# A graph-attention and expert kernel: one branch per group of blocks, with the softmax steps of the next group inside it

## The chip, the cores and the metric

One core of a Trainium2 chip runs the whole program. The metric is the device time of one launch in microseconds (us). The kernel before took 1065.63 us, the median of three runs (1064.85 to 1068.41).

## The reference

All in float32. N = 3125 nodes with 256 features, 50000 edges sorted by target, 8 heads, 8 experts.

```python
# layer 1: graph attention on n = layernorm(x)
h = (n @ W).reshape(N, H, C)
e = leaky_relu(a_src[src] + a_dst[dst], 0.2)      # a_src, a_dst: h against att_src, att_dst
e = exp(e - segment_max(e, dst)[dst])
alpha = e / (segment_sum(e, dst)[dst] + 1e-16)
x = x + segment_sum(h[src] * alpha[:, :, None], dst, N).mean(axis=1) + bias
# layer 2: on tokens = layernorm(x), out = tokens at first
probs = softmax(tokens @ router_w.T)              # the two largest, scaled to a sum of 1
out = out + weight * (gelu(tokens @ w1[e] + b1[e]) @ w2[e] + b2[e])      # for both experts
x = x + out
```

## The kernel before

The kernel has four stages: scores of the nodes and the tables that steer the rest; the edges; the projection with W and the router; and the experts. The change touches the edge stage, and a few setup instructions ahead of it.

**Blocks, quads, groups.** The 50000 edges are cut into 392 blocks of 128 in order of target. Four blocks are a quad. The blocks are worked on in ten groups (`GROUP_PLAN`, line 30): groups 0 to 5 have 48 blocks (12 quads), groups 6 to 8 have 32 (8 quads), group 9 has 8 (2 quads). The target nodes are cut into homes of 32 nodes, 100 in all, numbered from the other end; the first groups pass through many homes each (group 0 some 21, group 4 some 11), the last ones through few.

**POOL** (GpSimd) issues one gather per block (`gather`, line 693; the instruction is on line 698): it brings the rows of the block's sources from `node_table` into `rows`, a ring of 96 slots. From group 2 on, ahead of each quad's gathers it waits on `block_done` for the products of the block that had the slot 96 blocks before. Between two groups comes `far_blocks` (line 701), which waits on `alpha_ready` of the group two before (for groups 2 to 7) and then, for each run of `ITER` = 16 blocks, reads the flag `far`. With these inputs no run is far, so nothing else happens in it.

**DVE** (VectorE) makes the softmax. For each group, in this order (the loop on line 1700): `flags` (line 1560: where in the sorted line a new target begins, then on line 1577 `hot`, the one-hot places of the group's edges), `scores` (line 1582: it waits for the group's gathers, `got`, adds the two scores, and releases `e_ready`), `local_softmax` (line 1595, from `eT_done` on; releases `pieces_ready`), `join_pieces` (line 1617, from `pieces_done` on, softmax over the pieces of targets cut by chunk ends; releases `fac_ready`), `weigh` (line 1641, from `fac_done` on; releases `alpha_scan`), `rescale` (line 1662: it waits until all products of the groups before are done, and then scales the one open sum on line 1672; releases `rescaled`), `take_alpha` (line 1675), `spreads` (line 1688: one instruction on line 1694 for each quad, the one-hot places times alpha; the ring `spread` holds 8 quads, so from the ninth quad on each waits for the products of the quad eight before). In the last group `rescale` comes after `spreads`.

**PE** (TensorE) does the four steps of the next group's softmax between the products: `turn_scores` (three, two or one transposes, line 985), `gather_pieces` (line 990), `return_pieces` (lines 995 and 996), `turn_alpha` (line 1001). Each waits for DVE and DVE waits for each. The products of a block are two matmuls (four records in the trace, so a quad has 16) on line 932, into a ring of three homes in PSUM; ahead of a block PE waits on `acc_free` for its home. `group` (line 1006) waits for `rescaled` and then calls `blocks` (line 936) for stretches of quads. Each call of `blocks` reads `far` and has a branch of its own: products with fixed slots on one side, a loop over blocks for far runs on the other. A group of 12 quads is cut at each 16 blocks and at each step, and is five calls; groups 6 to 8 are four, four and five calls. Groups 0 to 3 are a loop of two turns (line 1029), the others are written out. The steps come after these quads (turn, pieces, factors, alphas):

```python
group(..., GB, 0, (5, 9, 12, 12))                      # groups 0 to 3
steps_of = {WHOLE - 2: (5, 9, 12, 12), WHOLE - 1: (6, 9, 11, 12), WHOLE: (2, 5, 8, 8), WHOLE + 1: (3, 6, 8, 8),
            WHOLE + 2: (3, 5, 7, 8)}                   # WHOLE = 6
```

**ACT** (ScalarE) takes each finished home out of PSUM (line 1214), clears it (lines 1218 and 1220, which releases `acc_free`) and stores it. A home that is open across a group's start waits for that group's `rescaled`.

After group 9 PE starts the projection (line 1053), whose first nodes SP loads once the products of group 8 are done (line 574).

Of the kernel before, what the change touches and what calls it, by code (L numbers as in the profile page):

```python
# [6 lines left out]
I32 = mybir.dt.int32  # L7
U8 = mybir.dt.uint8
ALU = mybir.AluOpType
# [22 lines left out]
ITER = 16  # L32
# [30 lines left out]
def gat_moe_kernel(nc, x, src, dst, W, att_src, att_dst, gnn_bias, router_w, w1, b1, w2, b2, out):  # L63
# [24 lines left out]
    ITERS = -(-NB // ITER)  # L88
# [5 lines left out]
    assert all(kb * ch == SHORT for kb, ch in GROUP_PLAN[WHOLE:-1]) and SHORT % ITER == 0 and SHORT == SPREAD_RING * QUAD  # L94
    assert all(first_of[g] % ROOM + first_of[g + 1] - first_of[g] <= ROOM for g in range(GROUPS))
    assert SLOTS * H <= 512 and GB % ITER == 0 and TILES % UNROLL == 0 and NS % ACC_RING == 1
# [31 lines left out]
    with ExitStack() as ctx:  # L128
# [139 lines left out]
        far_f = sb("far_f", [1, 2, ITERS])  # L268
        far = sb("far", [1, ITERS], I32)
        far_sum = sb("far_sum", [1, ITERS + 1])  # L270
        far_before = sb("far_before", [1, ITERS + 1], I32)
# [359 lines left out]
        def _(pool):  # L631
# [69 lines left out]
            def far_blocks(g):  # L701
                pool.wait_ge(alpha_ready, g + 1)
                for i in range(first_of[g] // ITER, -(-first_of[g + 1] // ITER)):
                    is_far = pool.value_load(far[0:1, i:i + 1], min_val=0, max_val=2 * NS)
                    with pool.If(is_far > 0):
                        before_i = pool.value_load(far_before[0:1, i:i + 1], min_val=0, max_val=NB)
                        with pool.Fori(0, min(ITER, NB - i * ITER) // 2) as s:
                            for j in range(2):
                                b = i * ITER + 2 * s + j
                                n_far = before_i + 2 * s + j  # L710
                                pool.wait_ge(far_done, n_far + 1)
                                pool.tensor_copy(far_rows[:, j, :].unsqueeze(1),
                                                 rows[:, bass.ds(i * ITER % ROOM + 2 * s + j, 1), 0:D])\
                                    .then_inc(far_rows_ready, 1)
                                more = pool.value_load(extras[0:1, bass.ds(b, 1)], min_val=0, max_val=NS)
                                before = pool.value_load(extra_before[0:1, bass.ds(b, 1)], min_val=0, max_val=NB + NS)
                                at = pool.value_load(home[0:1, bass.ds(b, 1)], min_val=0, max_val=NS - 1)
                                with pool.If(more > 0):
                                    with pool.Fori(0, more) as d:
                                        n = before + d  # L720
                                        pool.wait_ge(extra_done, n + 1)
                                        pool.wait_ge(extra_ready, n + 1)
                                        to = pool.snap((at + d) % NS)
                                        pool.tensor_tensor(extra_rel[:, :], dst_far[:, bass.ds(b, 1)],
                                                           home_at[0:BLK, bass.ds(to, 1)], ALU.subtract)\
                                            .then_inc(extra_rel_ready, 1)
                                        pool.wait_ge(extra_rel_ready, n + 1)
                                        pool.tensor_tensor(extra_hot[:, 0, :], ids[0:BLK, :],
                                                           extra_rel[:, 0:1].to_broadcast([BLK, HOME]),
                                                           ALU.subtract).then_inc(extra_rel_ready2, 1)  # L730
                                        pool.wait_ge(extra_rel_ready2, n + 1)
                                        pool.sem_inc(pool_mark, 1)
                                        pool.tensor_single_scalar(extra_hot[:, 0, :], extra_hot[:, 0, :], 0.0,
                                                                  op=ALU.is_equal).then_inc(extra_hot_ready, 1)
                                        pool.wait_ge(extra_hot_ready, n + 1)
                                        pool.tensor_tensor(
                                            extra[:, bass.ds(n % 2, 1), :].rearrange("p o (d h) -> p o d h", h=H),
                                            extra_hot[:, :, :].unsqueeze(3).to_broadcast([BLK, 1, HOME, H]),
                                            alpha[:, bass.ds(b, 1), :].unsqueeze(2).to_broadcast([BLK, 1, HOME, H]),
                                            ALU.mult).then_inc(extra_ready, 1)  # L740
# [107 lines left out]
        def _(pe):  # L848
# [87 lines left out]
            def blocks(it, slot, parity, quads):  # L936

                is_far = pe.value_load(far[0:1, bass.ds(it, 1)], min_val=0, max_val=2 * NS)
                with pe.If(is_far < 1):
                    for q in quads:  # L940
                        word = pe.value_load(words[0:1, bass.ds(it * (ITER // QUAD) + q, 1)], min_val=0, max_val=2 ** 31 - 1)
                        at_homes = pe.value_load(home_words[0:1, bass.ds(it * (ITER // QUAD) + q, 1)], min_val=0, max_val=2 ** 31 - 1)
                        mid = pe.snap((at_homes // 256) % 128 + 1)
                        last = pe.snap((at_homes // 256 ** 3) % 128 + 1)
                        pe.wait_ge(spread_ready, it * (ITER // QUAD) + (q + 1))
                        for s in range(QUAD):
                            if s == 0:
                                pe.wait_ge(acc_free, mid)
                            elif s == QUAD // 2:
                                pe.wait_ge(acc_free, last)  # L950
                            at = nc.s_assert_within(
                                (word // 256 ** s) % 128, 0, MAX_PLACE,
                                skip_runtime_bounds_check_because="a byte of places is 32 * (home % 3) + less than 16")
                            add_block(at, rows[:, slot + q * QUAD + s, :], spread[:, parity * ITER + q * QUAD + s, :])\
                                .then_inc(block_done, 1)
                with pe.Else():
                    before_it = pe.value_load(far_before[0:1, bass.ds(it, 1)], min_val=0, max_val=NB)
                    with pe.Fori(quads[0] * QUAD // 2, (quads[-1] + 1) * QUAD // 2) as s:
                        for e in range(2):
# [46 lines left out]
            def group(g, it, slot, parity, size, nxt, steps):  # L1006
# [3 lines left out]
                for i in range(-(-size // ITER)):  # L1010
                    last = min(size // QUAD, (i + 1) * per_iter)
                    cuts = sorted({i * per_iter, last} | {n for n in steps if i * per_iter < n < last})
                    for q0, q1 in zip(cuts, cuts[1:]):
                        blocks(it + i, slot + i * ITER, (parity + i) % 2, range(q0 - i * per_iter, q1 - i * per_iter))
                        if q1 == turn:
                            turn_scores(g + 1, kb_of(nxt))
# [1015 lines left out]
```

## Time and profile before

| | us |
|---|---|
| median of three runs | 1065.63 (1064.85 to 1068.41) |
| the profiled execution: its time | 1067.17 |
| its span, first to last instruction | 1065.4 |
| DVE's first spread | 197.1 |
| scores of group 5 start | 490.09 |
| products of group 9 end, projection begins | 688.86 |

The profiled execution is 1.8 us longer than its span, and 1.5 us above the median of the runs. Engines in the rows: PE is TensorE's matmul, PEld its weight load, DVE is VectorE, ACT ScalarE, POOL GpSimd, SP the DMA queue's engine. A row of the timeline gives the start, the length, the engine, the line, the operation, its operands and how many were merged; in brackets the idle time of the engine before it and what ended that. "issue" is time in which an engine waited for nothing that the profile shows.

### The profile page before, as it was taken

Reading aid. Unit: us, or ns where it says so; the run is one execution under the profiler, and the core shown is the slowest. Engines: PE = TensorE matmul, PEld = TensorE weight load, DVE = VectorE, ACT = ScalarE, POOL = GpSimd, SP = SyncE. Lnnn points to the kernel's source line nnn. Section 1 sums busy time; section 2 is a strip of 40 time slices with the busy share of each in tenths; the row PEclk is TensorE's granted clock in tenths of the full one; section 3 lists DMA queues with packets and bytes.
Section 4 is the critical chain, followed back from the end, with each engine's and each line's share of the span. In section 5 each row is a group of like instructions: output and inputs, shape, how many; then the busy total and the mean of one; then the engine's idle time right before and its main releaser. Section 6 shows DMA issues by size and latency. Waiting matters only on the chain.

```text
span 1065.4 us, 16957 instructions
## 1 busy us (share of the span) xinstructions
PE 711.7 (67%) x3746; PEld 633.7 (59%) x3747; DVE 691.0 (65%) x1934; ACT 358.8 (34%) x831; POOL 674.4 (63%) x705
## 2 busy tenths in 40 slices
PE   4981020456564665664766676699999997778884
PEld 3980010345554555664665575688888886668784
DVE  6898138545575655865777787547868877734552
ACT  3720021336553554342232110123322223345553
POOL 5787787777777777777777730353246255656665
PEclk9555555758787897786898888899999998889998
DMA  9634054668776776665565435298886652556663
GB/s 349 201 73 106 8 128 110 181 200 260 224 224 213 213 243 211 182 200 149 179 191 148 137 89 204 64 395 314 322 314 227 246 174 86 126 90 108 100 108 44
DMA packets 97130, 190.13 MB, mean 178 GB/s; under 512 B 24755, under 2 KB 54910, under 8 KB 95912
## 3 DMA queue, kind: packets, MB, share of 16 engines
q0 software_dynamic: 31680, 70.52, 27.4%
q1 hardware_dynamic: 50364, 72.93, 20.4%
q10 hardware_dynamic: 14960, 45.16, 11.1%
q8 instruction: 60, 0.98, 0.4%
q14 instruction: 66, 0.54, 0.2%
HBM read 124.74 MB, written 64.74 MB: 178 GB/s over the span
## 4 chain that ended last, share of the span: by engine, by line
PE 30%; POOL 20%; issue 16%; DVE 11%; DMA 10%; ACTq 6%; ACT 4%; POOLq 2%; SPq 1%; DVEq 1%
PE banks L932 14%; POOL ring L698 13%; PE banks L1053 12%; DMA out<-ring 6%; ACTq L1200 6%; POOL arena L690 2%; POOL starts_table L752 2%; ACT banks L1218 2%; DMA ring<-node_table,idx 2%; DVE arena L1694 2%; ACT arena L1214 1%; PE banks L1128 1%; ACT banks L1220 1%; DMA arena<-in_src 1%; PE banks L1073 1%
## 5 line engine op out<-in xcount | busy, mean ns | idle before, releaser
L698 POOL DMA_INDIRECT ring<-node_table,idx x392 | 411.6, 1050 | 122.0 <-issue 115.6
L932 PE MATMUL banks<-arena,ring 128*128 128x160 f32 x1568 | 290.2, 351 | 136.3 <-issue 72.1
L932 PEld LDWEIGHTS banks<-arena,ring 128*128 128x128 f32 x1568 | 269.6, 229 | 156.9 <-issue 156.7
L1214 ACT COPY arena<-banks 128x400 f32<-128x400 f32 x200 | 88.3, 492 | 263.9 <-PE banks L932 136.9
L810 POOL DMA_INDIRECT out<-ring x56 | 88.6, 1582 | 53.2 <-DMA out<-ring 33.6
L1053 PE MATMUL banks<-ring 128*128 128x256 f32 x544 | 120.5, 381 | 0.0
L1053 PEld LDWEIGHTS banks<-ring 128*128 128x128 f32 x544 | 102.5, 190 | 13.4
L1694 DVE TENSOR_TENSOR arena<-hot,arena 128x640 f32<-128x640 f32 x98 | 75.1, 822 | 50.6 <-PE banks L932 50.3
L1218 ACT COPY banks<-zeros 128x400 f32<-128x400 f32 x100 | 49.5, 495 | 87.6 <-ACT arena L1214 60.7
L1112 PEld LDWEIGHTS banks<-ring 128*128 128x128 f32 x448 | 64.1, 209 | 11.3 <-DVE ring L1922 7.8
L1112 PE MATMUL banks<-ring 128*128 128x128 f32 x448 | 65.8, 295 | 5.8 <-DVE ring L1922 5.8
L1128 PE MATMUL banks<-arena,ring 128*128 x224 | 65.9, 421 | 4.2 <-issue 4.1
L1946 DVE SCALAR_TENSOR_TENSOR ring<-banks,job_w,ring 128x256 f32<-128x256 f32 x56 | 27.1, 484 | 59.3 <-PE banks L1128 56.0
L798 POOL DMA_INDIRECT slot_table<-arena,slots x50 | 53.9, 1077 | 14.5 <-issue 13.7
L1053 PE MATMUL banks<-ring,arena 128*128 128x256 f32 x256 | 58.7, 389 | 0.0
L793 POOL COPY arena<-tags 128x3 f32<-128x3 f32 x25 | 3.6, 196 | 85.2 <-DVEq L1840 85.2
L1053 PEld LDWEIGHTS banks<-ring,arena 128*128 128x128 f32 x256 | 49.4, 195 | 6.9
L1128 PEld LDWEIGHTS banks<-arena,ring 128*128 128x128 f32 x224 | 41.7, 207 | 12.1 <-issue 7.8
L1220 ACT COPY banks<-zeros 128x400 f32<-128x400 f32 x100 | 48.8, 488 | 0.0
L886 PEld LDWEIGHTS banks<-va,ring 128*128 128x128 f32 x200 | 43.8, 333 | 0.4 <-DVE va L1362 0.4
L1250 ACT COPY ring<-banks 128x256 f32<-128x256 f32 x56 | 20.8, 373 | 69.0 <-PE banks L1100 67.8
L886 PE MATMUL banks<-va,ring 128*128 128x8 f32 x200 | 42.9, 355 | 0.3 <-DVE va L1362 0.3
(387 smaller groups left out, 1094.9 us busy)
## 6 DMA issues: line engine op xcount, KB each, us to landing
agg_table<-arena ACTq DMA_DIRECT2D x100, 400.0 KB, 3.4
ring<-agg_table SPq DMA_DIRECT2D x25, 1600.0 KB, 8.3
ring<-slot_table SPq DMA_DIRECT2D x56, 130.0 KB, 2.5
ring<-node_table,idx POOLq DMA_INDIRECT x392, 2.9
ring<-in_x SPq DMA_DIRECT2D x8, 640.0 KB, 14.5
arena<-in_L_ffn_w SPq DMA_DIRECT2D x16, 256.0 KB, 8.7
node_table<-ring SPq DMA_DIRECT2D x5, 640.0 KB, 5.3
ring<-in_L_gnn_W ACTq DMA_DIRECT2D x1, 2048.0 KB, 9.3
```

Source lines behind the costliest of these rows:

```text
L698: pool.indirect_dma_start(rows[:, b % ROOM, :], None, node_table, bass.IndirectOffsetOnAxis(idx[:, b:b + 1], 0)).then_inc(got[got_of(g)], 16)
L810: pool.indirect_dma_start(out, bass.IndirectOffsetOnAxis(xs[j % XS_RING][:, D:D + 1].bitcast(I32), 0), ybuf[j % Y_RING], None, bounds_chec ...
L886: m = pe.matmul(bank[a][:, t * H:(t + 1) * H], xT[:, t, k * P:(k + 1) * P], va[:, k, a * H:(a + 1) * H], start=(k == 0), stop=(k == 1))
L932: m = pe.matmul(columns[:, k, bass.ds(at * (UNIT * H), SPREAD * H)], lhs[:, k * P:(k + 1) * P], weights, start=False, stop=True, skip_grou ...
L1053: m = pe.matmul(bank[proj_bank(t)][:, 0:D], aggt[t % AGG_RING][:, k * H + h, :], W_sb[:, k, h * C:(h + 1) * C], start=(k == 0 and h == 0), ...
L1112: m = pe.matmul(h_bank[j % 2][:, f * P:(f + 1) * P], w1_now[j % 2][:, k, f * P:(f + 1) * P], xsT[j % 2][:, k, :], start=(k == 0), stop=(k ...
L1128: m = pe.matmul(y_bank[j % 2][:, 0:D], h_sb[j % 2][:, f, :], w2_sb[:, bass.ds(e, 1), f, :].rearrange("p e n -> p (e n)"), start=(f == 0), ...
L1200: return [act.value_load(row[0:1, v:v + 1], min_val=low, max_val=high) for row, low, high in ((blocks_to, 1, NB + 1), (extras_to, 2, NB + ...
L1214: act.copy(stage[j][:, k * SLOTS * H:(k + 1) * SLOTS * H], views[k]).then_inc(drained, 1)
L1218: act.copy(views[0], zeros[:, 0:1].to_broadcast([P, SLOTS * H]))
L1220: act.copy(views[1], zeros[:, 0:1].to_broadcast([P, SLOTS * H])).then_inc(acc_free, 1)
L1694: dve.tensor_tensor(spread[:, s:s + QUAD, :].rearrange("p s (d h) -> p s d h", h=H), hot[:, q * QUAD:(q + 1) * QUAD, :].unsqueeze(3).to_br ...
```

## The change

PE's `group` has one branch for all its quads, and the four steps of the next group's softmax stand inside it, after fixed quads: (3, 6, 9, 10) in groups 0 to 5 and (2, 4, 6, 8) in groups 6 to 8. The wait for `rescaled` stands inside the branch, behind the reads of the first quad's places. The flag `far` is one per group instead of one per 16 blocks. DVE makes flags and scores of the next group after the first eight quads of spreads, then spreads the rest, and then makes `hot` of the next group in a function of its own, `windows`. The last group is a call of `group` as well.

```diff
-            def blocks(it, slot, parity, quads):
-
-                is_far = pe.value_load(far[0:1, bass.ds(it, 1)], min_val=0, max_val=2 * NS)
+            def group(g, quad, slot, ring, size, nxt, steps):
+
+                turn, pieces, factors, alphas = steps
+
+                def softmax_step(done):
+                    if done == turn:
+                        turn_scores(g + 1, kb_of(nxt))
+                    if done == pieces:
+                        gather_pieces(g + 1, chunks_of(nxt))
+                    if done == factors:
+                        return_pieces(g + 1)
+                    if done == alphas:
+                        turn_alpha(g + 1, kb_of(nxt))
+
+                is_far = pe.value_load(far[0:1, bass.ds(g, 1)], min_val=0, max_val=2 * NS)
                 with pe.If(is_far < 1):
-                    for q in quads:
+                    for q in range(size // QUAD):
...
+                        if q == 0:
+                            pe.wait_ge(rescaled, g + 1)
+                        pe.wait_ge(spread_ready, quad + (q + 1))
...
+                        softmax_step(q + 1)
                 with pe.Else():
+                    before_g = pe.value_load(far_before[0:1, bass.ds(g, 1)], min_val=0, max_val=NB)
+                    cuts = sorted({0, size // QUAD} | {n for n in steps if n})
                     for q0, q1 in zip(cuts, cuts[1:]):
-                        blocks(it + i, slot + i * ITER, (parity + i) % 2, range(q0 - i * per_iter, q1 - i * per_iter))
-                        if q1 == turn:
...
+                        with pe.Fori(q0 * QUAD // 2, q1 * QUAD // 2) as s:
...
+                        softmax_step(q1)
...
-                    group(2 * pair + j, pair * (2 * per_group) + j * per_group, j * GB, (j * per_group) % 2, GB, 0, (5, 9, 12, 12))
-            steps_of = {WHOLE - 2: (5, 9, 12, 12), WHOLE - 1: (6, 9, 11, 12), WHOLE: (2, 5, 8, 8), WHOLE + 1: (3, 6, 8, 8),
-                        WHOLE + 2: (3, 5, 7, 8)}
-            for g in range(WHOLE - 2, GROUPS - 1):
-                group(g, first_of[g] // ITER, first_of[g] % ROOM, first_of[g] // ITER % 2, blocks_of(g), g + 1, steps_of[g])
-            pe.drain().then_inc(whole_done, 1)
-            pe.wait_ge(rescaled, GROUPS)
-            blocks(first_of[GROUPS - 1] // ITER, first_of[GROUPS - 1] % ROOM, first_of[GROUPS - 1] // ITER % 2, range(LAST_BLOCKS // QUAD))
+                    group(2 * pair + j, pair * (2 * per_group) + j * per_group, j * GB, j * per_group % SPREAD_RING, GB, 0, (3, 6, 9, 10))
+            for g in range(WHOLE - 2, GROUPS):
+                if g == GROUPS - 1:
+                    pe.drain().then_inc(whole_done, 1)
+                group(g, first_of[g] // QUAD, first_of[g] % ROOM, first_of[g] // QUAD % SPREAD_RING, blocks_of(g), min(g + 1, GROUPS - 1),
+                      (3, 6, 9, 10) if g < WHOLE else (2, 4, 6, 8) if g < GROUPS - 1 else (0, 0, 0, 0))
```

On DVE:

```diff
+            def windows(g):
+                if g:
+                    dve.wait_ge(spread_ready, first_of[g] // QUAD)
                 link(dve.tensor_tensor(hot[:, 0:blocks_of(g), :],
...
+            flags(0)
+            windows(0)
+            dve.wait_ge(score_d_ready, H)
+            scores(0)
             for g in range(GROUPS):
-                flags(g)
-                if g == 0:
-                    dve.wait_ge(score_d_ready, H)
-                scores(g)
                 local_softmax(g)
                 join_pieces(g)
                 at, cols = bound(g) if g else (0, ())
                 weigh(g)
                 if g < GROUPS - 1:
                     rescale(g, at, cols)
-                    take_alpha(g)
-                    spreads(g)
+                take_alpha(g)
+
+                quads = range(blocks_of(g) // QUAD)
+                spreads(g, quads[:SPREAD_RING])
+                if g < GROUPS - 1:
+                    flags(g + 1)
+                    scores(g + 1)
+                    spreads(g, quads[SPREAD_RING:])
+                    windows(g + 1)
                 else:
-                    take_alpha(g)
-                    spreads(g)
                     rescale(g, at, cols)
```

On POOL, `far_blocks` reads one flag per group in place of one per 16 blocks, with the body of its branch otherwise as it was. In DVE's setup the flags are reduced over the groups: six reductions in place of four, three scalings in place of one, all on one partition.

## Rows read from the trace of the kernel before

**Rows 1.** The page: the chain that ended last, by line, share of the span
```profile
PE banks L932 14%; POOL ring L698 13%; PE banks L1053 12%; DMA out<-ring 6%; ACTq L1200 6%; POOL arena L690 2%; POOL starts_table L752 2%; ACT banks L1218 2%; DMA ring<-node_table,idx 2%; DVE arena L1694 2%; ACT arena L1214 1%; PE banks L1128 1%; ACT banks L1220 1%; DMA arena<-in_src 1%; PE banks L1073 1%
```

**Rows 2.** POOL's gathers: groups of instructions, 165 to 623 us; then its timeline
```profile
L698 POOL DMA_INDIRECT ring<-node_table,idx x343 | 352.3, 1027 | 107.1 <-issue 100.7 <-PE banks L932 6.4
...
290.90 0.95 POOL L698 DMA_INDIRECT ring<-node_table,idx  x1 [0.30 <-issue]
...
488.45 0.95 POOL L698 DMA_INDIRECT ring<-node_table,idx  x1 [0.30 <-issue]
```

**Rows 3.** DVE's timeline: `hot` of group 5, then its softmax
```profile
479.89 1.16 DVE L1577 TENSOR_TENSOR hot<-ids,dst_rel 128x960 f32<-128x960 f32 x1
490.09 0.56 DVE L1587 TENSOR_TENSOR edge_z<-ring,arena 128x384 f32<-128x384 f32 x1 [9.04 <-DMA ring<-node_table,idx]
...
504.49 0.26 DVE L1611 TENSOR_TENSOR piece_in<-chunk_sel,ends 128x96 f32<-128x96 f32 x1
509.84 0.18 DVE L1622 COPY piece_m<-banks 8x32 f32<-8x32 f32 x1 [1.44 <-PE banks L990]
515.86 0.40 DVE L1639 TENSOR_SCALAR fac_diag<-ident,piece_f 8x8 f32<-8x8 f32 x1
518.58 0.19 DVE L1647 TENSOR_TENSOR piece_out<-banks,chunk_sel 128x32 f32<-128x32 f32 x1 [2.31 <-PE banks L996]
521.44 1.12 DVE L1672 TENSOR_TENSOR banks<-banks,old_scale 128x8 f32 x4
...
523.69 5.98 DVE L1694 TENSOR_TENSOR arena<-hot,arena 128x640 f32<-128x640 f32 x8
```

**Rows 4.** Waits, 490 to 689 us: engine line <- releaser, total, times, longest
```profile
DVE edge_z L1587 <- DMA ring<-node_table,idx: 10.1, 2, 9.0
DVE piece_out L1647 <- PE banks L996: 8.1, 3, 4.1
DVE arena L1602 <- PE banks L985: 5.9, 5, 2.1
DVE arena L1694 <- PE banks L932: 4.5, 4, 1.6
DVE piece_out L1647 <- issue: 4.5, 2, 2.5
DVE piece_m L1622 <- PE banks L990: 3.0, 4, 1.4
```

**Rows 5.** PE's timeline: turned scores and products of groups 4, 5 and 9
```profile
491.74 0.90 PE L985 MATMUL banks<-ident,edge_e 128*128 128x128 f32 x3 [11.22 <-DVEq L1593]
...
541.25 2.44 PE L932 MATMUL banks<-arena,ring 128*128 128x160 f32 x16 [0.53 <-issue]
543.52 0.38 PE L985 MATMUL banks<-ident,edge_e 128*128 128x128 f32 x2
...
565.35 2.44 PE L932 MATMUL banks<-arena,ring 128*128 128x160 f32 x16 [1.64 <-issue]
...
681.87 6.99 PE L932 MATMUL banks<-arena,ring 128*128 128x160 f32 x32 [5.49 <-issue]
```

**Rows 6.** PE's timeline: groups 2, 5 (first products), then 0
```profile
343.77 8.16 PE L932 MATMUL banks<-arena,ring 128*128 128x160 f32 x40 [7.28 <-DVE arena L1694]
...
525.19 11.40 PE L932 MATMUL banks<-arena,ring 128*128 128x160 f32 x64 [3.06 <-DVE arena L1694]
...
249.41 4.11 PE L932 MATMUL banks<-arena,ring 128*128 128x160 f32 x16 [2.83 <-issue]
```

**Rows 7.** DVE's timeline: factors of groups 7 and 9
```profile
604.35 0.19 DVE L1647 TENSOR_TENSOR piece_out<-banks,chunk_sel 128x32 f32<-128x32 f32 x1 [4.14 <-PE banks L996]
606.77 1.12 DVE L1672 TENSOR_TENSOR banks<-banks,old_scale 128x8 f32 x4
...
676.41 0.23 DVE L1681 COPY arena<-banks 128x64 f32<-128x64 f32 x1 [1.04 <-PE banks L1001]
```

**Rows 8.** Waits of the whole span: DVE in its setup
```profile
DVE arena L1553 <- DMA arena<-starts_table: 36.3, 1, 36.3
```

More of the change, by code:

```diff
@@ L31 @@
 QUAD = 4
-ITER = 16
 HOME = 32
@@ L87, in gat_moe_kernel @@
     GL = GROUP_KB * BLK
-    ITERS = -(-NB // ITER)
     PIECES = 2 * CHUNKS + 1
@@ L702, in far_blocks @@
                 pool.wait_ge(alpha_ready, g + 1)
[L703 to L740, printed above, removed]
@@ L934, in add_block @@
                 return m
-            def blocks(it, slot, parity, quads):
-                is_far = pe.value_load(far[0:1, bass.ds(it, 1)], min_val=0, max_val=2 * NS)
-                with pe.If(is_far < 1):
-                    for q in quads:
[L941 to L959, printed above, removed]
-                            b = it * ITER + (2 * s + e)
-                            at = pe.value_load(place[0:1, bass.ds(b, 1)], min_val=0, max_val=MAX_PLACE)
-                            start = pe.value_load(home[0:1, bass.ds(b, 1)], min_val=0, max_val=NS - 1)
-                            more = pe.value_load(extras[0:1, bass.ds(b, 1)], min_val=0, max_val=NS)
-                            before = pe.value_load(extra_before[0:1, bass.ds(b, 1)], min_val=0, max_val=NB + NS)
-                            pe.wait_ge(far_rows_ready, before_it + 2 * s + (e + 1))
-                            pe.wait_ge(acc_free, start + 1)
-                            pe.wait_ge(spread_ready, it * (ITER // QUAD) + (s // (QUAD // 2)) + 1)
-                            add_block(at, far_rows[:, e, :], spread[:, bass.ds(parity * ITER + 2 * s + e, 1), :])\
-                                .then_inc(block_done, 1)
-                            with pe.If(more > 0):
-                                with pe.Fori(0, more) as d:
-                                    n = before + d
-                                    pe.wait_ge(acc_free, start + d + 1)
-                                    pe.wait_ge(extra_ready, n + 2)
-                                    for k in range(2):
-                                        pe.matmul(columns[:, k, bass.ds(((start + d) % ACC_RING) * 512, HOME * H)],
-                                                  far_rows[:, e, k * P:(k + 1) * P], extra[:, bass.ds(n % 2, 1), :],
-                                                  start=False, stop=True, skip_group_check=True)
-                                    pe.drain().then_inc(extra_done, 1)
-                            pe.drain().then_inc(far_done, 1)
@@ L1686, in take_alpha, with spreads @@
                 dve.wait_ge(alpha_ready, g + 1)
-            def spreads(g):
-                for q in range(blocks_of(g) // QUAD):
+            def spreads(g, quads):
+                for q in quads:
                     quad = first_of[g] // QUAD + q
```

118 lines of the change are left out of this document (91 added, 27 removed).

## The prediction

> **What bounds the kernel now.** I read the page's chain first: PE's products (14%) and POOL's gathers (13%) head it [rows 1], so both hold part of the edge stage. The groups of instructions show which part is POOL's: from 165 to 623 us POOL issues 343 gathers of 1.03 us, and the idle time ahead of them is "issue" (0.3 us each); only 6.4 us in all is a wait for PE [rows 2]. Up to group 5 POOL is never held up, and DVE waits for the gathers: 9.04 us ahead of the scores of group 5, at T = 490.09 us [rows 3]. Whatever PE saves before that point is worth nothing. The groups from 6 on need fewer gathers, and from T to the last product at 688.86 the chain is DVE's own work and its waits for PE. That tail, 198.8 us, is where the change counts.
>
> DVE's waits in the tail [rows 4]: 12.6 for the factors (8.1 + 4.5), 5.9 for the turned scores, 4.5 in the spreads, 3.0 for the pieces, 1.0 for a gather (10.1 less the 9.0 that ends at T). Three small ones add 2.5: 1.04 for the last turned alpha [rows 7], 0.9 and 0.6 around `rescale`. To these comes the start of group 9: PE idles 5.49 us up to 681.87 [rows 5], and the last 2.5 of them, from the end of `rescale` at 679.3, are call and branch. **Sum before: 32.0 us**; I take 31.5, since some of the 0.6 is DVE's own.
>
> **The change, part by part.**
>
> *Branches.* A quad behind a branch starts 1.64 us after the step before it, a quad inside one 0.53 after the quad before it [rows 5]. So 1.1 us is saved at each of 34 calls (44 down to 10), some 37 us of PE. Before T all of it lies beside POOL and brings nothing. After T it shortens DVE's waits for PE; these I build anew.
>
> *Work moved behind T.* Spreads 9 to 12 of group 4 and `hot` (1.16 us) were done before the 9 us wait began [rows 3]. Now they follow `scores(5)`: four spreads at 0.75 (eight in 5.98) and 1.2, so **+4.2 us** on the chain, once; in the later groups the same work only changes places. Flags (4 us) still precede `scores` and stay under the wait.
>
> *DVE's waits after.* PE's pitch inside a branch is 2.44 + 0.53 = 2.97 us a quad [rows 5]. Under groups 4 and 5 (softmax 5 and 6, steps 3, 6, 9, 10):
> - The twelfth spread needs the fourth quad. PE: transposes 0.9 (three) or 0.5 (two) [rows 5], then 2.97; DVE has three spreads, 2.25. Waits 1.6 and 1.2.
> - Pieces: 0. `local_softmax` takes 12 us, three quads 9.
> - Factors: from the pieces released (504.75) DVE needs, without its 1.44 wait, 10.1 us to `fac_ready`; PE does three quads in 9.2. What is left is the step itself, 0.8; for group 6, with shorter scans, 1.1.
> - `rescale` needs all products of the group. Before, they were done at this point. Now, after the factors, PE does one quad (2.97), the transposes (0.9 or 0.55) and quads 11 and 12 (5.94); DVE's `weigh` covers 2.86 [rows 3] or 2.42 [rows 7]. Waits 7.0 and 7.0.
>
> Sum 9.4 + 9.3. Under groups 6 and 7 (steps 2, 4, 6, 8): the scores are turned under `hot`, pieces 0, factors 0.8, then two quads against `weigh`: 5.94 − 2.42 = 3.5; 4.3 each. Under group 8: 0.8 + 5.94 + 0.4 − 2.0 (a shorter `weigh`) = 5.1. Start of group 9, its places already read: 0.2. **Sum after: 32.6 us.**
>
> *The rest, at nothing.* The DVE setup gains four instructions of 0.2 us on one partition; they stand ahead of DVE's 36 us wait for the starts table [rows 8]. POOL reads fewer flags, but the gather behind three such reads follows after the same 0.30 us as any other (290.90 [rows 2]), so the reads cost nothing now and save nothing. The nodes for the projection are loaded after group 8's products, perhaps 7 us later than now; the first `add_node` has more than that in hand.
>
> *POOL, if the cover goes.* PE now has three quads before it waits for the next group's scores, not five. The gathers of a quad take 5.4 us; those of group 6 start at 488.45 [rows 2], and quad 4 of group 4 is done near 495, before POOL asks for it at 504.7. Later quads follow in the same order. It is closest in groups 0 and 1, where homes are many and ACT's clearing of each makes a quad some 5 us (one there took 4.11 with 2.83 idle before it [rows 6]): I get group 0's last quad near 284 and POOL's need for it near 287; `alpha_ready` of group 1 near 286 against POOL's arrival at 290.9 [rows 2]. Price between 0 and 5 us; I take 0.
>
> **Sum:** 4.2 + 32.6 − 31.5 = **+5.3 us**. The profiled execution would go from 1067.2 to 1072.5; against the median of the runs, 1.5 lower, 1065.6 + 5.3 = 1070.9, rounded to 1071. 0.3% is 3.2 us, about what can be told from no change.
>
> **Rivals.**
>
> *A, faster: the quads close up.* The four quads between the last step and `rescale` are priced with 0.53 us gaps. Without gaps a quad is 2.44: the waits for `rescale` fall to 5.4 and 5.4, 2.5 and 2.5, 3.2, those for the fourth quad to 1.1 and 0.7; with factors at 0.8 and the start of 0.2, 25.0 in all, so −2.3. If group 9's two quads, 6.99 us now [rows 5], ran at 2.7 each, 1.6 more: 1061.7 us. It decides at a pitch near 2.7. For it: group 5's first four quads took 11.40, 2.85 each [rows 6]. Against: 2.85 is the best row, and gives +4. Chance 0.16.
>
> *B, much slower: leaving the branch.* The code for far runs is now one piece of five loops per group, and PE jumps over all of it at the group's end. A group's first product comes 3.06 us after PE's last work, all of it DVE's chain; where the loop jumps back it was 7.28 [rows 6]. If each exit costs that, 4.2 is added where DVE's 3 us no longer cover it: in full in group 9 (`whole_done` stands behind the exit), some 2 in group 5: 1077. The Trainium skill, "Runtime: NRT & Kernel Launch", section Instruction fetch mechanics, says that a taken branch whose target is outside the fetched window stalls for a DMA; it speaks for this rival, and of the rows here only the one of the loop's turn agrees. Chance 0.12.
>
> *C, slower: the low clock falls on the exposed quads.* A quad took 2.44 at the full clock (2.4 GHz) and 4.11 in a stretch granted 1.2 GHz [rows 6]. Some ten quads now stand bare in front of DVE, and PE idles longer before the steps. Half of them at 1.2 GHz with gaps closing (3.6 against 2.97) adds 4 to 7: 1076. Chance 0.12.
>
> *D, no change.* A pitch of 2.75 for 2.97, on some twelve quads that DVE waits out, takes 2.6 off: +2.7, 1068. Chance 0.17.
>
> *E, POOL is held* in groups 0 to 2, by 3 to 5 us beside the +5.3: 1075. Chance 0.06.
>
> **Numbers.** The forecast keeps 0.37. Slower: 0.37 + 0.12 + 0.12 + 0.06 = 0.67; same 0.17; faster 0.16. The range runs from A's 1062 to a little past B, 1078.5.
>
> **What would show it.** Right: the scores of group 5 still near 490; a wait of 7 us ahead of line 1672's successor in the softmax of groups 5 and 6 and of 3.5 in 7 and 8, released by the products; no 1.6 us "issue" within a group; waits for pieces gone; the scores of group 9 some 6 us later than now and the projection 5 later. Wrong: group 5's scores moved (POOL was held, or freed), the exposed quads at 2.5 us, or a gap of over 4 us ahead of group 9's products.

## The result and the profile after

The kernel after takes 1083.56 us (median of 8 runs, 1081.36 to 1087.19), the kernel before 1065.76 us beside it (median of 8, 1062.16 to 1069.08). The ratio is 1.0169, with a 95% interval of 1.0147 to 1.0192. The change costs 17.8 us; the prediction had +5.3. The profiled execution of after took 1080.29 us, with a span of 1078.3. It was quicker than all eight of those runs, and that of before lies 1.4 us above its median, so the two profiles are only 12.9 us apart in span.

**The head.** The groups of instructions for POOL, 165 to 623 us, answer to [rows 2]; DVE's timeline around the scores of group 5 and their softmax answers to [rows 3].

```profile
L696 POOL DMA_INDIRECT ring<-node_table,idx x339 | 343.9, 1015 | 113.9 <-issue 104.0 <-PE banks L929 9.7 <-DVE arena L1680 0.3
```

```profile
486.71 0.56 DVE L1586 TENSOR_TENSOR edge_z<-ring,arena 128x384 f32<-128x384 f32 x1 [4.74 <-DMA ring<-node_table,idx]
...
494.26 0.83 DVE L1693 TENSOR_TENSOR arena<-hot,arena 128x640 f32<-128x640 f32 x1 [3.56 <-PE banks L929]
495.12 1.16 DVE L1576 TENSOR_TENSOR hot<-ids,dst_rel 128x960 f32<-128x960 f32 x1
496.31 0.95 DVE L1601 TENSOR_TENSOR_SCAN arena<-arena,banks 128x384 f32<-128x384 f32 x1
...
508.10 0.26 DVE L1610 TENSOR_TENSOR piece_in<-chunk_sel,ends 128x96 f32<-128x96 f32 x1
...
518.18 0.45 DVE L1638 TENSOR_SCALAR fac_diag<-ident,piece_f 8x8 f32<-8x8 f32 x1
520.62 0.19 DVE L1646 TENSOR_TENSOR piece_out<-banks,chunk_sel 128x32 f32<-128x32 f32 x1 [1.99 <-issue]
...
530.84 1.13 DVE L1671 TENSOR_TENSOR banks<-banks,old_scale 128x8 f32 x4 [7.48 <-PE banks L929]
```

POOL is not held: the gathers still bound the head, and the scores of group 5 start 3.4 us earlier than before (486.71 against 490.09). POOL's gathers were 12 ns shorter on average (1015 against 1027), which over some 290 of them makes 3.5 us. I don't put that down to the change: this start lay between 483.5 and 487.8 us in the kernels with the new order in all groups (run 4 apart) and between 482.6 and 490.1 in the others, and with one profile of each that tells nothing.

**The tail** holds the loss: in the profiles it is 18.0 us longer, while the head is 3.4 shorter and what follows the tail 1.7 shorter. That 18.0 comes so near to the 17.8 of the medians is in part chance. In runs 1 to 3 below, which take the time of the kernel before, the tail is 198.2, 199.4 and 202.7 us long. The windows of before and then of after, from the scores of group 5 to the last product (us, busy time and instruction count of PE, PEld, DVE, ACT, POOL, then the granted clock, the DMA share and GB/s):

```profile
490.10:688.90 198.80, 134.81 (x771) 124.61 (x772) 152.31 (x438) 36.10 (x80) 112.19 (x109) 0.86 0.47 145
```

```profile
486.70:703.50 216.80, 145.32 (x803) 135.59 (x804) 157.15 (x443) 39.72 (x88) 110.29 (x107) 0.83 0.44 138
```

The tail grew from 198.8 to 216.8 us, +18.0. DVE is busy 4.84 us longer (the moved spreads and `hot`, priced at 4.2) and idle 59.65 us in place of 46.49: **+13.2 us of waiting**, priced at +1.1. DVE's waits in this window answer to [rows 4] (the `edge_z` row is the wait that ends at 486.71, so it lies ahead of the tail), and two rows of PE's stand under them:

```profile
DVE banks L1671 <- PE banks L929: 21.5, 4, 7.5
DVE piece_out L1646 <- PE banks L947: 7.2, 4, 2.2
DVE arena L1693 <- PE banks L929: 5.7, 3, 3.6
DVE edge_z L1586 <- DMA ring<-node_table,idx: 4.7, 1, 4.7
DVE arena L1680 <- PE banks L952: 3.5, 1, 3.5
DVE piece_out L1646 <- issue: 2.0, 1, 2.0
DVE arena L1601 <- PE banks L936: 1.2, 1, 1.2
DVE banks L1671 <- PEq L1030: 0.9, 1, 0.9
```

```profile
PE banks L941 <- DVE piece_in L1610: 21.2, 5, 9.6
PE banks L929 <- DVE arena L1693: 20.8, 5, 5.5
```

Two rows belong together: DVE waits 21.5 us for products ahead of `rescale` (line 1671), and PE stands idle for nearly the same length, 21.2 us, ahead of the pieces (line 941). In before the first was 0.9 us and the second had no row. PE's timeline under group 4 and at the start of group 5, which answers to [rows 5, 6], shows how they hang together:

```profile
488.36 0.90 PE L936 MATMUL banks<-ident,edge_e 128*128 128x128 f32 x3 [3.63 <-DVEq L1592]
489.99 8.82 PE L929 MATMUL banks<-arena,ring 128*128 128x160 f32 x48 [0.73 <-DVE arena L1693]
508.41 0.49 PE L941 MATMUL banks<-piece_in,head_sel 128*8 128x96 f32 x2 [9.60 <-DVE piece_in L1610]
510.14 8.74 PE L929 MATMUL banks<-arena,ring 128*128 128x160 f32 x48 [1.24 <-issue]
...
520.79 4.11 PE L929 MATMUL banks<-arena,ring 128*128 128x160 f32 x16 [1.38 <-issue]
...
525.07 2.41 PE L929 MATMUL banks<-arena,ring 128*128 128x160 f32 x16
528.15 2.44 PE L929 MATMUL banks<-arena,ring 128*128 128x160 f32 x16 [0.68 <-issue]
535.90 9.50 PE L929 MATMUL banks<-arena,ring 128*128 128x160 f32 x48 [5.31 <-DVE arena L1693]
```

Between the turned scores and the pieces DVE needs 19 us (489.3 to 508.4), and PE is given three quads, 8.8 us. The 9.6 us that it stands there would have held three quads more. These are done at 520.8 to 530.6 instead, and `rescale`, which DVE reaches at 523.4, waits for them. One of them (520.79) ran in 4.11 us, the time of a quad at 1.2 GHz [rows 6]; the granted clock was 0.58 there.

### The profile page after: what moved, and what is told of

It is laid out like the page before. It is cut to its first block, busy times and chain, and to the rows that moved or that the text cites. A ratio compares the mean times of both kernels' runs of the same rounds, so it can differ in the third digit from the quotient of the medians.

```text
span 1078.3 us, 16735 instructions
## 1 busy us (share of the span) xinstructions
PE 708.5 (66%) x3746; PEld 632.6 (59%) x3747; DVE 692.3 (64%) x1938; ACT 358.5 (33%) x831; POOL 669.4 (62%) x705
## 3 DMA queue, kind: packets, MB, share of 16 engines
q10 hardware_dynamic: 14960, 45.16, 11.2%
## 4 chain that ended last, share of the span: by engine, by line
PE 30%; DVE 23%; POOL 13%; issue 13%; DMA 9%; ACTq 4%; ACT 3%; PEld 2%; POOLq 1%; PEldq 1%; DVEq 1%; SPq 0%
PE banks L1047 12%; PE banks L929 11%; POOL ring L696 10%; DMA out<-ring 6%; ACTq L1194 4%; DVE arena L1693 3%; POOL starts_table L749 2%; DVE arena L1324 2%; PEld banks L929 2%; PE banks L883 2%; PE banks L1106 1%; DMA ring<-node_table,idx 1%; ACT banks L1212 1%; PE banks L1122 1%; DMA ring<-agg_table 1%
## 5 line engine op out<-in xcount | busy, mean ns | idle before, releaser
L696 POOL DMA_INDIRECT ring<-node_table,idx x392 | 407.4, 1039 | 130.1 <-issue 120.1
L1047 PEld LDWEIGHTS banks<-ring 128*128 128x128 f32 x544 | 102.5, 190 | 13.4
L1106 PEld LDWEIGHTS banks<-ring 128*128 128x128 f32 x448 | 61.8, 203 | 13.8 <-DVE ring L1926 10.3
L1671 DVE TENSOR_TENSOR banks<-banks,old_scale 128x8 f32 x36 | 6.3, 175 | 61.8 <-PE banks L929 46.2
L941 PE MATMUL banks<-piece_in,head_sel 128*8 128x96 f32 (+1 forms) x20 | 4.4, 317 | 59.1 <-DVE piece_in L1610 59.1
```

Source lines behind the costliest of these rows:

```text
L696: pool.indirect_dma_start(rows[:, b % ROOM, :], None, node_table, bass.IndirectOffsetOnAxis(idx[:, b:b + 1], 0)).then_inc(got[got_of(g)], 16)
L1047: m = pe.matmul(bank[proj_bank(t)][:, 0:D], aggt[t % AGG_RING][:, k * H + h, :], W_sb[:, k, h * C:(h + 1) * C], start=(k == 0 and h == 0), ...
L1106: m = pe.matmul(h_bank[j % 2][:, f * P:(f + 1) * P], w1_now[j % 2][:, k, f * P:(f + 1) * P], xsT[j % 2][:, k, :], start=(k == 0), stop=(k ...
```

## The experiments

Each ran in five rounds beside the kernel before, whose median lay between 1060.99 and 1063.97 us in them, so runs are compared by their ratio to it. Two readings of the profile stood against each other. **Pacing:** the new steps put too few quads beside DVE's long stretches, and the rest comes bare ahead of `rescale`. **The branch's end:** jumping over the far code delays each group. The first three runs take the change apart, the next two price single costs, and the others test the pacing.

### 1. The branch alone

Kernel after with DVE's order and the steps of before.

```diff
-                spreads(g, quads[:SPREAD_RING])
+                spreads(g, quads)
                 if g < GROUPS - 1:
                     flags(g + 1)
+                    windows(g + 1)
                     scores(g + 1)
-                    spreads(g, quads[SPREAD_RING:])
-                    windows(g + 1)
-    group(..., GB, 0, (3, 6, 9, 10))
+    group(..., GB, 0, (5, 9, 12, 12))       # and steps_of as before for groups 4 to 8
```

> The changed kernel with DVE's order of before (all spreads, then flags, one-hot places and scores of the next group) and the softmax steps after the quads of before; what is left of the change is the one branch per group. Theory 'bare quads' (the loss is the work that the new step places and the new order put in front of DVE behind the scores of group 5): the branch alone helps, DVE's waits for PE between the scores of group 5 and the projection fall from 32 to about 24 us (pieces 3 to under 1, turned scores 6 to 4, start of group 9 2.5 to 1.2, factors 12.6 to about 9), so 4 to 8 us faster than before, ratio 0.993 to 0.996. Theory 'the long branch itself' (leaving it costs a fetch that reaches DVE): slower than before by 5 us or more, ratio 1.005 or above.

Measured 1062.49 us, ratio 0.9999 (0.9978 to 1.0020): merging the branches brings nothing by itself, against what was expected. DVE's waits in its tail, 488 to 686.2 us (11.5 of the first row end at the scores of group 5):

```profile
DVE edge_z L1587 <- DMA ring<-node_table,idx: 12.2, 2, 11.5
DVE arena L1602 <- PE banks L936: 8.5, 5, 3.5
DVE arena L1694 <- PE banks L929: 7.2, 4, 2.9
DVE piece_out L1647 <- PE banks L947: 6.7, 4, 1.9
DVE piece_out L1647 <- issue: 1.7, 1, 1.7
```

The factors' waits fell from 12.6 to 8.4 (6.7 + 1.7). But the waits for turned scores rose from 5.9 to 8.5 and those in the spreads from 4.5 to 7.2 [rows 4], and 2.1 us stand ahead of `rescale`, where it was 0.9. PE's first products of groups 5 and 7 come 5.79 and 6.11 us after its last work, where they came after 3.06 and 3.18. What the inside of the branch saves, its end takes; runs 5 and 10 price that end.

### 2. DVE's order alone

Kernel before with `windows` as a function of its own and the new order of spreads, flags and scores.

> The kernel before with its branches and steps, and only DVE's new order (flags and scores of the next group after eight spreads, then the rest, then the one-hot places). Theory 'bare quads': the moved work adds some 4.8 us behind the scores of group 5 and nothing else gets longer, the turned scores' waits shrink by 2: 2 to 5 us slower, ratio 1.002 to 1.005, no wait ahead of the rescale. Theory 'the order is the whole loss': 12 us or more slower, ratio 1.011 or above.

Measured 1062.12 us, ratio 0.9999 (0.9977 to 1.0020): a shade under what was expected, and no change. The moved work, 4.2 us in the prediction, does not show: the tail is 199.4 us against 198.8.

### 3. The steps undone

Kernel after, branch and order kept, with the steps of before.

```diff
-    (3, 6, 9, 10) and (2, 4, 6, 8)
+    (5, 9, 12, 12) for groups 0 to 4, then (6, 9, 11, 12), (2, 5, 8, 8), (3, 6, 8, 8), (3, 5, 7, 8)
```

> The changed kernel with only the steps put back after the quads of before (5, 9, 12, 12 and the like). Theory 'bare quads': the waits of 7.5, 7.3, 3.4 and 3.3 us ahead of the rescale are gone (to under 1 each), of which some 4 us come back as waits for the factors, so 14 to 19 us faster than the changed kernel and within 4 us of the kernel before, ratio 0.997 to 1.003. Theory 'the long branch itself' or 'the order': it stays 10 us or more slower than before, ratio 1.009 or above.

Measured 1062.16 us, ratio 1.0009 (0.9990 to 1.0028). The steps are the loss: with them undone, 1.6 of the 1.69 per cent go. This holds with the one branch and the new order in place; no run has the new steps on the many branches of before.

### 4. DVE's register reads moved

The factors' waits in the tail of after were 1.65 to 2.18 us where PE's step takes 0.8. Between `join_pieces` and `weigh` DVE calls `bound`, three reads of registers for `rescale`. This run makes them ahead of `local_softmax`.

```diff
+                at, cols = bound(g) if g else (0, ())
                 local_softmax(g)
                 join_pieces(g)
-                at, cols = bound(g) if g else (0, ())
```

> The changed kernel with DVE's three register reads of the group's bound moved from between the factors and the weighing to the top of the group's softmax, where DVE waits for the turned scores or has just waited. Theory: the wait for the factors, 1.7 to 2.2 us in each group where I had priced 0.8, is DVE's own reads and not PE; it falls to about 0.9, and the tail of five groups loses 3 to 5 us: ratio to the kernel before 1.012 to 1.014 where the changed kernel has 1.017. Rival: the reads cost the same at the top (they delay the first scan) or the wait is PE's, no change, 1.017.

Measured 1094.84 us, ratio 1.0316 (1.0290 to 1.0342): much slower, where a small gain was expected. The factors' waits did fall to 0.70, 0.91 and 0.86 in groups 7, 8 and 9 (from 1.65, 1.66 and 1.69), so there the reads were the cause of what lay above the step. In groups 5 and 6 they stayed at 1.62 and 2.01, since there PE began the step 1.0 and 1.4 us after DVE had released the factors. In group 6 of after it was so already: the factors were out at 568.12, PE's step stands at 569.65, and DVE goes on 0.04 us behind it. But at the new place nothing covers them; DVE's timeline, softmax of group 7:

```profile
603.33 0.82 DVE L1576 TENSOR_TENSOR hot<-ids,dst_rel 128x640 f32<-128x640 f32 x1
607.22 0.69 DVE L1601 TENSOR_TENSOR_SCAN arena<-arena,banks 128x256 f32<-128x256 f32 x1 [3.07 <-issue]
```

The first scan stands 3.07 us behind (1.89 and 1.92 in groups 8 and 9), with "issue" for a cause. In the five softmaxes of the tail 11.6 us come so ahead of the first scan (1.2 before the move) and 3.1 go ahead of the factors. The tail is 9.0 us longer than in after (492.6 to 718.5). Group 5's scores start 5.9 later too; why the head lost that much was not traced.

### 5. No branch at all

Kernel after without the test of `far` and without the code for far runs, which these inputs never take. It leaves that code out.

```diff
-                is_far = pe.value_load(...)
-                with pe.If(is_far < 1):
+                if True:
...
-                with pe.Else():
...
```

> The changed kernel without the branch and without the code for far runs on PE (no run is far with these inputs; POOL's side stays). Steps and order as changed. In the changed kernel PE's first product of a group starts 4.6 to 5.5 us after its last work, before it was 3.1 to 3.7. Theory 'leaving the long branch costs PE some 2 us a group and part of that reaches DVE': the gap falls to about 3.1, the extra wait for the fourth quad in groups 5 and 6 and the 0.9 and 1.2 around group 9 go, 3 to 6 us less than the changed kernel, ratio to before about 1.012 (from 1.017). Theory 'the exit is covered': no change, 1.017. Theory 'the branch is the loss': ratio near 1.00.

Measured 1076.91 us, ratio 1.0121 (1.0099 to 1.0144). By the times the long branch costs about 5 us (1.0169 less 1.0121; the two intervals just miss each other), as expected. PE's first products of groups 5, 6 and 9 without it (those of 7 and 8 come after 3.42 and 3.27):

```profile
532.87 8.46 PE L929 MATMUL banks<-arena,ring 128*128 128x160 f32 x48 [3.82 <-DVE arena L1663]
...
581.84 7.49 PE L929 MATMUL banks<-arena,ring 128*128 128x160 f32 x32 [3.49 <-DVE arena L1663]
...
692.78 6.28 PE L929 MATMUL banks<-arena,ring 128*128 128x160 f32 x32 [3.34 <-DVEq L1642]
```

With the branch the same gaps are 5.31, 5.47, 4.67, 4.61 and 5.08 us, 1.2 to 2.0 longer each and 7.8 in all. Two of those rows in the kernel after:

```profile
585.24 6.58 PE L929 MATMUL banks<-arena,ring 128*128 128x160 f32 x32 [5.47 <-DVE arena L1693]
...
696.17 7.40 PE L929 MATMUL banks<-arena,ring 128*128 128x160 f32 x32 [5.08 <-issue]
```

Hardly any of these 7.8 us reaches DVE here. Without the branch the wait for turned scores (1.2) and the one for `whole_done` (0.9) are gone, but others are as long or longer, and the tail, 215.6 us (483.5 to 699.1), is only 1.3 shorter than in after:

```profile
DVE banks L1641 <- PE banks L929: 22.8, 4, 8.6
DVE arena L1663 <- PE banks L929: 6.2, 2, 4.0
```

So the extra waits for the fourth quad (5.7 in after) are not the branch's, against the expectation. Of the 6.2 us between the two profiled spans 3.2 lie ahead of the scores of group 5. Where the 5 us of the medians lie is not shown.

### 6. Which steps: only the short groups' new

Kernel after with the steps of before in groups 0 to 5 and (2, 4, 6, 8) in 6 to 8.

> The changed kernel with the steps of the groups of 12 quads put back as before and those of the groups of 8 as changed (2, 4, 6, 8). Shares out the loss: by the changed kernel's waits the softmaxes of groups 5 and 6 hold 7.5 + 7.3 us ahead of the rescale and those of 7 and 8 hold 3.4 + 3.3, the last one 3.5 ahead of its alpha. If the loss is these waits, 4 to 8 us slower than the kernel before (ratio 1.004 to 1.008) and 10 to 13 faster than the changed one. If the steps of the long groups do not matter, it stays at 1.015 or above.

Measured 1064.46 us, ratio 1.0013 (0.9995 to 1.0032): less than expected. Nearly the whole loss belongs to the long groups' (3, 6, 9, 10). In the short groups the waits only change places. DVE's waits in the tail, 485.9 to 688 us:

```profile
DVE banks L1672 <- PE banks L929: 8.1, 3, 3.3
DVE piece_out L1647 <- PE banks L947: 6.8, 4, 1.8
DVE arena L1602 <- PE banks L936: 5.5, 2, 4.9
DVE arena L1681 <- PE banks L952: 3.6, 1, 3.6
```

In the profile of run 3 the same four rows are 2.6, 7.5, 12.9 and 1.9: 24.9 us against 24.0 here.

### 7. Pieces later

Kernel after with another tuple in the long groups.

```diff
-    (3, 6, 9, 10)
+    (3, 9, 11, 12)
```

> The kernel after with the steps of groups 0 to 5 at (3, 9, 11, 12) in place of (3, 6, 9, 10): the scores are still turned after the third quad, but six quads instead of three stand between that and the pieces. Pacing theory (TensorE stands idle 9.6 us ahead of the pieces, and the quads that it could have done there stand bare ahead of rescale): the wait ahead of rescale falls from 7.5 to about 2 us in the softmax of groups 5 and 6, the pieces wait stays under 1 us, so some 11 of the 18 us lost come back: ratio 1.006 (1.003 to 1.009). Rival (turning the scores early, after three quads, and the late spreads are what costs): the ratio stays over 1.012, with the rescale wait moved to the factors.

Measured 1068.45 us, ratio 1.0048 (1.0023 to 1.0074), inside what the pacing theory gave. Waits in its tail, 486 to 692 us, first of DVE and then of PE (PE's over 486 to 704):

```profile
DVE banks L1671 <- PE banks L929: 9.1, 4, 4.2
DVE piece_m L1621 <- PE banks L941: 3.3, 1, 3.3
```

```profile
PE banks L941 <- DVE piece_in L1610: 6.5, 3, 3.0
```

PE's idle time ahead of the pieces fell from 21.2 to 6.5 us and DVE's ahead of `rescale` from 21.5 to 9.1. In the long groups the wait ahead of `rescale` is down to 1.3 and 0.3; 7.5 of the 9.1 stand in groups 7 and 8, whose steps are as in after. One wait for pieces, in group 6, came to 3.3 where under 1 was expected. Seven tenths of the loss (1.21 of 1.69 per cent) come back by giving PE three quads more where DVE is busy longest, with early turned scores and late spreads left as they are. The factors' step went from the ninth to the eleventh quad with it, and that was not tried by itself.

### 8. The last step later

(3, 6, 9, 12) in place of (3, 6, 9, 10).

> The kernel after with only the alphas' step of groups 0 to 5 moved from the tenth to the twelfth quad: (3, 6, 9, 12). Pacing theory: rescale waits for quads 11 and 12 in any case, so the wait ahead of it falls by the step's own 1 us and the same appears ahead of the turned alphas: ratio 1.017 within 0.002. Rival (the last step's place is what matters, since before it stood after the last quad): the ratio falls under 1.01.

Measured 1079.73 us, ratio 1.0157 (1.0124 to 1.0191), as the pacing theory had it: where the alphas are turned hardly matters, since `rescale` waits for quads 11 and 12 in any case. The waits ahead of it in groups 5 and 6 fell by 0.8 and 0.9 us, to 6.65 and 6.41; the wait for turned alphas that was to appear in their place is not in the rows.

### 9. Balanced steps, with one branch and with many

The long groups before group 5 keep DVE's order and the steps of before. From group 5 on DVE has the new order, and the quads are shared out by the length of DVE's stretches. In the trace of after these are 12.1 us from the first scan to the pieces, 10.3 to the factors and 2.7 in `weigh` in group 5, and 9.2, 9.2 and 2.4 in group 7.

```diff
-                spreads(g, quads[:SPREAD_RING])
+                early = SPREAD_RING if g >= WHOLE - 1 else len(quads)
+                spreads(g, quads[:early])
...
+    steps_of = {4: (5, 9, 12, 12), 5: (4, 8, 11, 12), 6: (2, 5, 8, 8), 7: (2, 5, 8, 8), 8: (2, 4, 7, 8)}
```

> One branch per group, with the quads shared out by DVE's own stretches (12 us to the pieces, 10 to the factors, under 3 for the weighing in long groups; 9, 9 and 2.4 in short ones): steps (5, 9, 12, 12) up to group 4, (4, 8, 11, 12) in group 5, (2, 5, 8, 8) in 6 and 7, (2, 4, 7, 8) in 8; DVE's order of before up to group 4, so that spreads and one-hot places stay under the wait for the gathers, and the new one from group 5 on. Theory: from the run with the old steps it takes off the 3 to 4 us of moved work, some 4 of the wait for the turned scores of group 6 and 2 to 3 each of those of groups 8 and 9: 8 to 12 us faster than before, ratio 0.989 to 0.993. Rival: the waits only move to the factors and the rescale, ratio 0.998 or above.

Measured 1060.21 us, ratio 0.9956 (0.9930 to 0.9982): **faster than both kernels**, though by less than expected. DVE's waits in its tail, 482.6 to 678.2 us (10.2 of the first row end at the scores of group 5):

```profile
DVE edge_z L1587 <- DMA ring<-node_table,idx: 16.9, 3, 10.2
DVE piece_out L1647 <- PE banks L947: 11.5, 5, 3.1
DVE arena L1602 <- PE banks L936: 2.9, 2, 1.9
DVE arena L1694 <- PE banks L929: 2.1, 1, 2.1
DVE banks L1672 <- PEq L1031: 2.1, 1, 2.1
```

The wait for products ahead of `rescale` is down from 21.5 to 0.7 (the last row is that for `whole_done`). And 6.7 us of waits for gathers now stand inside the tail: ahead of the scores of groups 6 and 8 the gathers are the last to come, so what PE gave up there counts only in part.

The same order and steps on before's many branches:

> The same order and steps as the run before it, on the kernel before, with its branch per stretch of quads. Tells what merging the branches is worth once PE's wait places are set right. If the 1.1 us per entered branch counts: 3 to 6 us slower than the run before it, ratio 0.994 to 0.998. If leaving one long branch costs as much as several short ones: the same as the run before it within 2 us.

Measured 1063.88 us, ratio 0.9999 (0.9980 to 1.0018). With balanced steps the single branch is worth about 0.4%; the two intervals just touch. On many branches the balanced steps gain nothing, so the 0.4% needs both.

### 10. Balanced steps without the branch

The kernel of run 9 (one branch) with test and far code left out as in run 5.

> The balanced kernel (one branch, steps by the length of VectorE's stretches) with the branch and the code for far runs left out, so that nothing is jumped over at a group's end. If the exit costs the same 5 us as in the kernel after: ratio 0.991 (1055 us), with the gap ahead of a group's first product 2 us shorter. Rival (with balanced steps the exit lies beside VectorE's work): ratio 0.9956 as with the branch.

Measured 1054.89 us, ratio 0.9912 (0.9878 to 0.9947), as the first expectation had it. The branch costs 0.44% here, 4.7 us, if the two runs' intervals, which overlap a little, are taken at their middles. The tails are 195.8 us with it and 192.2 without. PE's first products of group 6, with the branch (run 9) and then without:

```profile
563.07 6.17 PE L929 MATMUL banks<-arena,ring 128*128 128x160 f32 x32 [6.45 <-DVE arena L1694]
```

```profile
561.90 6.28 PE L929 MATMUL banks<-arena,ring 128*128 128x160 f32 x32 [3.27 <-DVE arena L1664]
```

In groups 5, 7 and 9 they are 5.96, 6.17 and 6.30 with it and 2.87, 2.66 and 3.34 without: 3.0 to 3.5 us each, more than in run 5. In group 8 both are 2.66, but with the branch PE pauses for 1.07 us within the first quads. DVE's waits without it, 487.2 to 679.3:

```profile
DVE edge_z L1557 <- DMA ring<-node_table,idx: 23.0, 4, 11.4
DVE piece_out L1617 <- PE banks L947: 10.8, 5, 3.0
```

11.6 us (23.0 less 11.4) of waits for gathers are now inside the tail: as PE gets faster, the bound goes back to POOL.

## Why the prediction was wrong

Its sign was right and its bound too: the head did not move with PE, and the loss is DVE's waits for PE in the tail. Its size was wrong, +5.3 against +17.8. The step that failed is the sum of DVE's waits after, 32.6 us; they came to 44.3 (the rows of after without `edge_z`, 42.0, two small ones of 1.1, and 1.2 at the start of group 9). Term by term:

- *`rescale`*: priced 7.0, 7.0, 3.5, 3.5; measured 7.48, 7.33, 3.36, 3.32. Right within 0.5 us in all. In group 5 that is luck in part: from the factors' step to the end of quad 12 PE took 11.2 us where 9.8 was priced (the quad at 520.79 ran at the low clock), and DVE's reads held it back by the 1.2 us that made up for it.
- *Pieces, nothing*: right; no such wait is in the rows.
- *Moved work, +4.2*: 4.8. Right.
- *Factors*: priced at the step itself, 0.8 (1.1 in group 6), five times; measured 1.99, 2.18, 1.65, 1.66, 1.69. **4.9 us missed.** In group 6 (1.1 of it) PE's three quads ended 1.5 us behind the factors. The other 3.8 are DVE's own register reads, as run 4 shows for groups 7 to 9; no step of PE can make them shorter. The rows hinted at it: in before 4.5 of the 12.6 us for factors stood as "issue" [rows 4]. I counted all 12.6 as a wait that would go.
- *Late spreads and `hot`*: priced 1.6 and 1.2; measured 3.56 and 2.13, and 0.5 ahead of one `hot`. **3.4 missed**, behind quads that ran in part at 1.2 GHz. The granted clock was 0.57 from 489.9 to 494.3, over the quad that the twelfth spread of group 4 waits for, and 0.71 from 535.9 to 545.4, over the first three quads of group 5. The branch's end is not the cause: without it these waits are 6.2 in place of 5.7 (run 5).
- *Last group*: priced 4.3 behind the factors and 0.2 at its start; measured 1.16 for the turned scores, 3.48 for the turned alpha, 0.90 for `whole_done` and 1.2 to the first product. **2.2 missed**: the turned alpha came cheaper than priced, but PE starts groups 8 and 9 later behind the branch's end (1.16 and 0.90 are gone in run 5, and 1.2 is 0.4 there), and the wait for `whole_done` had been left out.
- *Products of group 9*: 7.40 against 6.99 us, 0.4.
- *Branches, 1.1 us saved at each*: too much. The 1.64 us stood behind a softmax step, the 0.53 behind a quad. In after, with no branch between, a quad behind a step mostly starts 1.0 to 1.4 us later (1.24 and 1.38 in the timeline above). And group 5 of before was six calls, not five, so 45 went down to 10. What the sum used is the 0.53, also for quads behind a step.

The misses add up to 10.9, and with 0.5 for `rescale` 11.4, of the 12.1 us by which the idle time was underpriced.

**The rivals.** B was half right: leaving the long branch costs, some 5 us in all by the times (runs 5 and 10), but 1.2 to 2.0 us of PE's time at each group in after (up to 3.5 in run 9) and not 4.2 at one. Its 1077 lay nearest and still fell short. Its sign, a gap of over 4 us ahead of group 9's products, came (5.08), but could not tell: in before that gap was 5.49. The Trainium skill, "Runtime: NRT & Kernel Launch", section Instruction fetch mechanics, says that a taken branch to code outside what was fetched stalls until that has come; the runs without the branch agree with it in direction. They took branch and code away together, so which of the two costs was not told apart. C was in part at work: the granted clock was 0.75 over the softmax of group 5 (486.7 to 542.1) where before had 0.81 (490.1 to 541), and 0.83 over the tail in place of 0.86; how many us that cost was not measured by itself. A fell (the bare quads at 525.07 and 528.15 stand 3.1 us apart), and so did D and E.

**What the sum hid.** Priced wait by wait, the change came out as a swap: 31.5 us go, 32.6 come. The runs show what makes it a loss. PE has the same quads to do in any case; what the steps' places set is how much of that lies beside DVE. The steps hold 1.6 per cent (run 3), and three numbers of the long groups' tuple 1.2 (run 7). The 21 us ahead of `rescale` were in the sum at their right size, so the pacing is why the change loses against other steps; the terms above are why it lost by more than forecast. Most of the 9.6 us that PE idles ahead of the pieces could have been worked out beforehand: DVE needs 12 us in `local_softmax` and 4.2 + 1.6 for the late spreads and their wait, against three quads in 9. I used that inequality to say "pieces, nothing" and did not ask what PE does in the time left.

## What to carry to other kernels

Where two engines hand work back and forth and one has filler work between the steps, share the filler out by the length of the other engine's stretches, and check both directions: a wait priced at nothing on one side is idle time on the other, and it comes back as bare work at the next join. An idle row whose releaser is "issue" may be the engine's own time (here register reads), which no partner's speed removes; the same reads also lay in rows that name the partner (1.65 us "<-PE banks L947", 0.70 without them). A wait is priced by when each side is ready, not by its row. Merging branches saves the gap of each, and the exit of the new one takes some of it back: here it brought nothing until the steps were balanced, then 0.4 per cent at the edge of the noise.

## What was not expected of the hardware

Three register reads of DVE cost 0.7 to 1.0 us of idle time per group beside PE's step (groups 7 to 9), and 1.9 to 3.1 us ahead of the first scan, where nothing ran beside them (run 4). The end of a long branch, with the read and the test at the next one's start, put PE's next product 1.2 to 2.0 us later (run 5) and 3.0 to 3.5 in four of five groups of run 9 (run 10).
